# A deformable-sampling vision tower on one core: half of the tokens of an image pair per pipeline step

## The chip, the cores and the metric

The kernel runs on one core of a Trainium2 chip. The metric is device time in microseconds (us), the median of several executions; less is better. Names of engines: PE multiplies matrices, DVE is the vector engine, ACT the scalar engine, POOL issues the indirect gathers, SP the plain transfers.

## What is computed

32 images of 64 channels, 128 x 128 pixels. Each gives 1024 query tokens (a 32 x 32 grid) and a class token. Cut to what matters, the reference is:

```python
q_feat = bilinear_sample(feature_map, grid)            # 4 weighed corners per grid point
off = gelu(layer_norm(q_feat @ W_o1 + b_o1)) @ W_o2 + b_o2   # 8 heads x 2 offsets
sampled = bilinear_sample(feature_map, grid + off)     # 8 points per token, 4 corners each
out = softmax(queries . (sampled @ W_k)) . (sampled @ W_v)   # attention over the 8 points
h = concat(cls_tok, out)
h = h + rwkv(layernorm(h))   # a recurrence over the tokens in order (running max, two sums), then a small ffn
h = h + moe(layernorm(h))    # router picks 1 of 32 experts per token
```

## The kernel before

Two images (a pair) are worked on side by side, in two halves of the 128 partitions where channels lie on partitions. A token tile is 128 tokens; a pair has 16 of them. One core does a pipeline with an iteration per pair. In iteration `it`:

- **preparation** (`q0`, `q1`, one for each image of pair `it+1`): DVE weighs the four corners of every grid point and adds two of the four sums (`grid_corners`, L950 and L952), PE transposes (`qt`, L491), multiplies (`qo`), DVE and ACT do the offset network, `sampling_points` ends it, and `commit_points` (L1002 to L1011) writes the gather's indices and the weights `mix`.
- **sampling** of pair `it`: for each of 16 tiles POOL issues 8 indirect gathers (L453) into a ring of 4 tile slots, DVE weighs the gathered pixels (`weigh`, L1023, two instructions), PE sums and transposes them (`sample`, L516, 16 matmuls), ACT copies the result out (L707), and for every two tiles PE makes keys and values (`project`, L530), DVE makes scores (`score`, L1035) and the weighted values (`attend`, L1051).
- **part 1** (the recurrence and the ffn) of pair `it-1`, and **part 2** (the experts) of the pair before, on tiles of 512 or 1024 columns.

An iteration has 32 slots; a tile is weighed every second slot. Each engine runs its own program, and hand-made tables give the slot of each stage: `SCHEDULE` for PE and the matching ACT work, `VECTOR_AT` for DVE, `SCALAR_AT` for ACT. Inside an engine everything is in program order, so a wait holds up all that stands behind it. `COMMIT_AT = (22, 11)` puts the indices of the next pair's first image at slot 22 and those of a pair's second image at slot 11 of the iteration that samples them. Before a tile, POOL waits for those indices and for the weigh four tiles back:

```python
if n % TILES == 0:
    pool.wait_ge(index_ready.sem, index_ready.at(it, n // TILES + 1))
pool.wait_ge(weighted.sem, weighted.at(it, n - RING + 1))
```

Iterations 0 and 1 and the last ones are written out, 2 to 14 are a loop of 13 turns; a straight start prepares the first pair. The last two iterations sample nothing and have tables of their own (`LAST_...`). The matmuls outside sampling share two accumulator banks, `work_ps`, in turn. The class token is iteration 0's part 1, and the recurrence's state after it is the start for every image (L1125).

Of the kernel before, what the change touches and what calls it, by code (L numbers as in the profile page):

```python
# [14 lines left out]
P = 128  # L15
# [9 lines left out]
PAIR_TILES = 2 * TILES  # L25
# [23 lines left out]

S_GW, S_BASE, S_RANK = 0, TILES * 4, TILES * (4 + 2 * HEADS)  # L50
# [4 lines left out]
SLOTS = 4 * (2 * TILES) // 2  # L55

# [16 lines left out]
]  # L73

VECTOR_AT = {
    "grid_corners0": 2, "moe_input": 3, "mix_input0": 4, "take_logits": 4, "choose": 6, "mix_input1": 7,
    "features0": 7, "normalised0": 9, "running_max": 10, "gelu0": 12, "running_sums": 13, "add_moe0": 13,
    "mixed_sums": 14, "mixed_exponent": 15, "sampling_points0": 15, "mixed": 16, "add_mix": 16, "add_moe1": 19,
    "grid_corners1": 20, "ffn_input": 22, "features1": 24, "normalised1": 25, "gate_exponent": 26, "gelu1": 26,
    "add_ffn0": 30, "add_ffn1": 31, "sampling_points1": 31,  # L80
}
SCALAR_AT = {
    "feature_std0": 6, "update": 10, "gelu_exp0": 10, "output": 10, "mixed_log": 14, "mixed_quotient": 14,
    "feature_std1": 23, "gelu_exp1": 24, "gate": 27,
}


COMMIT_AT = (22, 11)

QUERIES_AT = (17, 1)  # L90

LAST_SCHEDULE = [
# [8 lines left out]
]  # L101
LAST_VECTOR_AT = {
    "mix_input0": 4, "moe_input": 5, "take_logits": 7, "choose": 8, "mix_input1": 12, "running_max": 12,
    "running_sums": 12, "add_moe0": 12, "mixed_sums": 12, "mixed_exponent": 15, "mixed": 15, "add_mix": 15,
    "ffn_input": 17, "add_moe1": 21, "gate_exponent": 26, "add_ffn0": 28, "add_ffn1": 31,
}
LAST_SCALAR_AT = {
    "update": 11, "output": 15, "mixed_log": 15, "mixed_quotient": 16, "gate": 22,
# [4 lines left out]

def work_uses(schedule, parts):

    names = [(part, name) for _, part, group in schedule if part in parts for name in group]
    return {key: n for n, key in enumerate(names)}, len(names)
# [36 lines left out]
def vit_kernel(nc, pixels, grid, cls, weights, vectors, consts, shape_vectors, out):  # L154
    images = out.shape[0]
    pairs = images // 2
    first_looped, last_looped = 2, pairs - 2
    VECTOR_STEPS, SCALAR_STEPS = 97, 18

    all_parts = (1, 2, "q0", "q1")  # L160
    position, per_iteration = {}, {}
    for kind in ((("q0", "q1"), False), ((1, "q0", "q1"), False), (all_parts, False), ((1, 2), False),
                 ((1, 2), True), ((2,), True)):
        position[kind], per_iteration[kind] = work_uses(LAST_SCHEDULE if kind[1] else SCHEDULE, kind[0])

    def parts_of(it):

        if not isinstance(it, int):
            return all_parts
        if it < 0:  # L170
            return ("q0", "q1")
        parts = ((1,) if it <= pairs else ()) + ((2,) if it > 0 else ())
        return parts + (("q0", "q1") if it < pairs - 1 else ())

    def is_last(it):
        return isinstance(it, int) and it >= pairs

    def kind_of(it):
        return parts_of(it), is_last(it)

    def uses_before(it):

        if not isinstance(it, int):
            return (it - first_looped) * per_iteration[all_parts, False] + uses_before(first_looped)
        return sum(per_iteration[kind_of(x)] for x in range(-1, it))

    def bank_of(it, part, name):

        n = position[kind_of(it)][(part, name)]
        if isinstance(it, int):  # L190
            n += uses_before(it)
            return n % 2, n // 2
        before = (it - first_looped) * (per_iteration[all_parts, False] // 2) + uses_before(first_looped) // 2
        return n % 2, before + n // 2

    with ExitStack() as ctx:
# [16 lines left out]
        image_base = sb("image_base", [P, 1])  # L213
# [9 lines left out]
        attended = sb("attended", [P, TILES, 2, C])  # L223
# [13 lines left out]
        queries = sb("queries", [P, 2, TILES, C])  # L237
        index = sb("index", [P, 2, TILES * HEADS], I32)

        h0 = sb("h0", [P, NQ])  # L240
        xc = sb("xc", [P, NQ])
        rs1 = sb("rs1", [P, NQ])
        rs2 = sb("rs2", [P, NQ])
        relu_r = sb("relu_r", [P, NQ])
        x1 = sb("x1", [P, NQ])
        hn = sb("hn", [P, NQ])
        state_o = sb("state_o", [P, NQ + 1])
        state_p = sb("state_p", [P, NQ + 1])
        state_q = sb("state_q", [P, NQ + 1])
        wide = sb("wide", [P, 4, NQ])  # L250
        hidden = wide[:, :, :].rearrange("p a (h n) -> p (a h) n", h=2)

        hm = sb("hm", [P, NQ])
        xm = sb("xm", [P, NQ])
        rm = sb("rm", [P, NQ])
        nm = sb("nm", [P, NQ])
        logits = sb("logits", [P, TILES, 2, EXPERTS])
        logit_top = sb("logit_top", [P, TILES, 2])
        choice = sb("choice", [P, TILES, P])
        choice_t = sb("choice_t", [P, NQ])  # L260
        others_t = sb("others_t", [P, NQ], BF16)
# [5 lines left out]
        mix = ctx.enter_context(nc.psum_tensor("mix", [P, 2, TILES, HEADS, 4], F32))  # L267
# [11 lines left out]
        slot_gathered = [signal(f"slot_gathered{k}", PAIR_TILES // RING * HEADS * 16) for k in range(RING)]  # L279
        tiles_started = signal("tiles_started", PAIR_TILES)  # L280
        weighted = signal("weighted", PAIR_TILES)
        points_full = signal("points_full", PAIR_TILES)
        points_copied = signal("points_copied", PAIR_TILES)
        kv_full = signal("kv_full", 2 * PAIR_TILES)
        scores_ready = signal("scores_ready", TILES)
        probs_ready = signal("probs_ready", TILES)
        values_used = signal("values_used", TILES)
        attended_ready = signal("attended_ready", TILES)
        grid_requested = signal("grid_requested", 2)
        halves_done = signal("halves_done", 2)  # L290
        grid_loaded = signal("grid_loaded", 32)
        grid_summed = signal("grid_summed", 2)
        feature_var = signal("feature_var", 2)
        feature_std = signal("feature_std", 2)
        gelu_arg = signal("gelu_arg", 2)
# [35 lines left out]
        def cols(h):  # L331
            return slice(h * HALF, (h + 1) * HALF)
# [1038 lines left out]
```

## Time and profile before

| | |
|---|---|
| median of the runs | 4018.37 us (4005.41 to 4047.33, 3 runs) |
| the profiled execution | 3999.06 us, span on the core 3997.2 us |
| DVE busy | 2361.9 us, 59% |
| PE busy | 2507.6 us, 63% (weight loads 1550.6 us beside it) |
| POOL busy | 2116.0 us, 53% |
| ACT busy | 1342.5 us, 34% |
| mean granted PE clock | 0.787 of full speed |

No engine is busy all the time, so the waits have to be read. The table of waits says for an engine and a line how long it stood idle just before that instruction and what ended this; "remote" there, and "another core or an unknown queue" in the chain of work that ended last, means that the profile has no event that explains the release. There is only one core here, so the code must say what was waited for. The table by stretches gives the busy time of each engine in a piece of the run, and the timeline the single instructions.

### The profile page before, as it was taken

The numbers are of one execution on the slowest core, as the hardware profiler recorded it, in microseconds if no ns is written. First come the engines' busy times: TensorE is split into PE (matmuls) and PEld (weight loads), VectorE is DVE, ScalarE is ACT, GpSimd is POOL, SyncE is SP. The second block draws the span as 40 slices with busy tenths as digits, with TensorE's granted clock in tenths as the row PEclk, the third lists the DMA queues.
The fourth block names the chain that finished last, engine by engine and source line by source line (L and its number), as shares of the span: only waits on it lengthen the run. The fifth ranks groups of instructions, "written<-read, shape, count | busy, mean of one in ns | idle before, by whom it ended". The sixth has DMA issues, their size and how long they took to land.

```text
span 3997.2 us, 38794 instructions
## 1 busy us (share of the span) xinstructions
PE 2507.6 (63%) x12472; PEld 1550.6 (39%) x12472; DVE 2361.9 (59%) x3121; ACT 1342.5 (34%) x2326; POOL 2116.0 (53%) x2052
## 2 busy tenths in 40 slices
PE   2457556675665757556574755757567574756688
PEld 2334333443433534334342433434334343433343
DVE  3657556674655757456573755757556573755571
ACT  1324223342422424233342422324233242423354
POOL 4464656456465555546555464645646555465500
PEclk6778778787777878777786877878777786877799
DMA  4232322223232232322223232322322223222200
GB/s 130 69 98 72 90 85 74 81 80 96 64 102 67 75 93 72 95 75 76 87 79 95 62 101 63 89 78 75 95 74 77 87 76 87 72 82 82 74 16 11
DMA packets 139147, 315.24 MB, mean 79 GB/s; under 512 B 68896, under 2 KB 69152, under 8 KB 134816
## 3 DMA queue, kind: packets, MB, share of 16 engines
q0 software_dynamic: 98304, 268.57, 23.5%
q1 hardware_dynamic: 40736, 45.58, 3.5%
q14 instruction: 81, 0.66, 0.1%
q8 instruction: 26, 0.43, 0.0%
HBM read 305.62 MB, written 8.40 MB: 79 GB/s over the span
## 4 chain that ended last, share of the span: by engine, by line
another core or an unknown queue 30%; DVE 29%; issue 20%; PE 16%; ACT 5%; DVEq 1%; DMA 0%; ACTq 0%; SPq 0%
DVE weighed L1023 8%; PE work_ps L468 6%; PE points_ps L516 4%; DVE products L1051 3%; DVE scores L1038 2%; DVE products L1035 2%; PE work_ps L497 1%; PE kv_ps L530 1%; PE work_ps L616 1%; PE work_ps L579 1%; DVE state_p L1096 1%; DVE state_o L1083 1%; DVE scores L1058 1%; PE work_ps L609 1%
## 5 line engine op out<-in xcount | busy, mean ns | idle before, releaser
L453 POOL DMA_INDIRECT gathered<-pixels,index x2048 | 2115.8, 1033 | 1695.5 <-DVE weighed L1023 733.5
L516 PE MATMUL points_ps<-c_sb,weighed 128*128 128x128 f32 x4096 | 639.0, 309 | 409.4 <-issue 203.3
L516 PEld LDWEIGHTS points_ps<-c_sb,weighed 128*128 128x128 f32 x4096 | 550.3, 161 | 553.7 <-issue 332.6
L1023 DVE TENSOR_TENSOR weighed<-gathered,mix 128x1024 f32<-128x1024 f32 x512 | 600.4, 1214 | 40.6 <-issue 36.0
L707 ACT ACTIVATE sampled_t<-points_ps 128x512 f32<-128x512 f32 x256 | 153.3, 599 | 1278.9 <-remote 676.4
L1035 DVE TENSOR_TENSOR products<-kv_ps,queries 128x1024 f32<-128x1024 f32 x128 | 156.2, 1220 | 652.6 <-remote 646.9
L530 PE MATMUL kv_ps<-w_sb,sampled_t 64*128 64x128 f32 x4096 | 319.2, 304 | 226.5 <-ACT sampled_t L707 129.7
L468 PE MATMUL work_ps<-hn,w_sb 128*128 128x512 f32 x544 | 339.6, 757 | 120.6 <-issue 58.9
L530 PEld LDWEIGHTS kv_ps<-w_sb,sampled_t 64*128 64x128 f32 x4096 | 280.1, 209 | 293.6 <-issue 137.9
L609 PE MATMUL work_ps<-nm,w_sb 128*128 128x512 f32 x544 | 285.3, 606 | 24.0 <-DVE xm L1186 20.7
L579 PE MATMUL work_ps<-wide,w_sb 128*128 128x512 f32 x272 | 156.7, 730 | 186.7 <-DVE rs L1146 184.9
L1058 DVE TENSOR_REDUCE scores<-products 128x128 f32<-128x1024 f32 x128 | 245.3, 1917 | 0.0
L616 PE MATMUL work_ps<-moe_hidden,w_sb 128*128 128x512 f32 x544 | 239.9, 594 | 0.0
L835 ACT ACTIVATE moe_hidden<-work_ps,v_sb 128x512 f32<-128x512 f32 x272 | 186.7, 687 | 131.5 <-PE work_ps L610 126.4
L468 PEld LDWEIGHTS work_ps<-hn,w_sb 128*128 128x128 f32 x544 | 115.0, 236 | 273.7 <-issue 141.8
L1051 DVE TENSOR_TENSOR products<-kv_ps,probs 128x1024 f32<-128x1024 f32 x128 | 156.0, 1219 | 83.4 <-ACT probs L712 56.0
L468 PE MATMUL work_ps<-rs,c_sb 128*128 128x512 f32 x136 | 92.2, 789 | 123.3 <-ACT rs L728 103.5
L727 ACT ACTIVATE xc<-work_ps 128x512 f32<-128x512 f32 x68 | 40.7, 599 | 376.8 <-remote 369.0
L1146 DVE TENSOR_TENSOR rs<-work_ps,rs 128x512 f32<-128x512 f32 x34 | 23.5, 691 | 240.4 <-remote 212.9
L1161 DVE TENSOR_TENSOR logits<-work_ps,v_sb 128x256 f32<-128x256 f32 x34 | 14.1, 424 | 254.9 <-remote 249.9
L579 PEld LDWEIGHTS work_ps<-wide,w_sb 128*128 128x128 f32 x272 | 62.8, 243 | 258.9 <-issue 238.2
L1038 DVE TENSOR_REDUCE scores<-products 128x128 f32<-128x1024 f32 x128 | 156.1, 1220 | 4.4
(166 smaller groups left out, 3379.8 us busy)
## 6 DMA issues: line engine op xcount, KB each, us to landing
grid_px<-grid SPq DMA_DIRECT2D x32, 1024.0 KB
gathered<-pixels,index POOLq DMA_INDIRECT x2048
out<-rm SPq DMA_DIRECT2D x32, 256.0 KB
w_sb<-weights SPq DMA_DIRECT2D x1, 2176.0 KB, 7.7
moe_hidden<-consts SPq DMA_DIRECT2D x1, 512.0 KB, 8.3
attended<-cls SPq DMA_DIRECT2D x1, 512.0 KB, 12.0
c_sb<-consts SPq DMA_DIRECT2D x1, 192.0 KB, 8.4
s_sb<-shape_vectors SPq DMA_DIRECT2D x1, 96.0 KB, 8.6
```

The costliest lines, as they stand in the source:

```text
L453: pool.indirect_dma_start(gathered[:, n % RING, k * PATCH:(k + 1) * PATCH], None, pixels, bass.IndirectOffsetOnAxis(ap=index[:, n // TILES ...
L468: pe.matmul(bank, lhsT, rhs, start=True, stop=True).then_inc(filled_now, 1)
L516: mm = pe.matmul(points_ps[:, j * P:(j + 1) * P], weighed[:, n % 2, at:at + 2 * C], ident, is_transpose=True, start=(q == 0), stop=(q == 3))
L530: mm = pe.matmul(kv_ps[:, 2 * (n % 2) + e, j * P:(j + 1) * P], sampled_t[rows, n % 2, j, :], w_sb[rows, W_KV, :], start=True, stop=True)
L579: mm = pe.matmul(bank, w(W_DN + k), hidden[:, 4 * h + k, :], start=(k == 0), stop=(k == 3))
L609: pe.matmul(bank, w(W_MU + k), nm[:, cols(h)], start=True, stop=False)
L616: mm = pe.matmul(bank, w(W_MD + k), moe_hidden[:, k, :], start=False, stop=(k == 2 * BLOCKS - 1))
L1023: ins = dve.tensor_tensor(to[:, :, :, e, :], g[:, :, e, :, :], wt[:, :, e, :].unsqueeze(3).broadcast_to([P, HEADS // 2, 4, C]), ALU.mult)
L1035: step(dve.tensor_tensor(products[:, :, :, :], kv[:, :, 0:C].rearrange("p (t k) n -> p t k n", t=2), queries[:, b, t:t + 2, :].unsqueeze(2 ...
L1038: step(dve.tensor_reduce(scores[:, :, :, :].rearrange("p t k h -> p (t k h)"), products[:, :, :, :].rearrange("p t k (h d) -> p (t k h) d" ...
L1051: dve.tensor_tensor(products[:, :, :, :].rearrange("p t k (h d) -> p (t k) h d", h=HEADS), kv[:, :, C:2 * C].rearrange("p k (h d) -> p k h ...
L1058: mark(dve.tensor_reduce(scores[:, :, :, :].rearrange("p t k h -> p t (k h)"), products[:, :, :, :].rearrange("p t k c -> p t c k"), AX_X, ...
```

## The change

The pipeline's step becomes half of the tokens of a pair: 4 tiles of each image, 8 tiles of sampling, 16 slots. There are 34 steps after two preparing ones: 0 and 1 straight, 2 to 29 a loop of 28 turns, 30 to 33 straight, all with one table. Parts 1 and 2 work on tiles of 512 columns once per step; the recurrence is handed from the first half to the second (`states`), or begun anew from `first_states`.

```diff
 SCHEDULE = [
+    (10, "q", ["ht"]), (10, 2, ["md"]), (11, 1, ["wo"]), (11, 1, ["cenf"]), (12, 2, ["out"]), (12, 1, ["varf"]),
...
 VECTOR_AT = {
+    "moe_input": 2, "take_logits": 4, "choose": 4, "features": 6, "mix_input": 6, "commit_first": 6,
...
+GRID_AT = {0: (0, 3), 1: (3, 6), 2: (6, 8)}
-COMMIT_AT = (22, 11)
```

The grid's corners are no longer weighed by DVE but, from step 0 on, by ACT in place, 32 instructions of 64 columns a step, and summed by PE, which transposes both rows of corners into one accumulator (the two preparing steps keep DVE's way):

```diff
+            def weigh_grid(s, first, last):
+                act.wait_ge(turned.sem, turned.at(s + 2, 0))
+                act.wait_ge(grid_loaded.sem, grid_loaded.at(s + 2, 32))
+                for n in range(first, last):
+                    for q in range(4):
+                        px = grid_px[:, n, q * C:(q + 1) * C]
+                        at = T_GW + 4 * (n // 2) + q
+                        ins = act.activation(px, px, ACT.Copy, scale=turning[:, 0, at:at + 1])
...
+                            for y in range(rows):
+                                mm = pe.matmul(bank[:, t * P:(t + 1) * P],
+                                               grid_px[:, 4 * h + t, 2 * y * C:2 * (y + 1) * C], ident,
+                                               is_transpose=True, start=(y == 0), stop=(y == rows - 1))
```

The indices and weights of a step's 8 tiles are written in two pieces of 2 tiles per image, at slots 6 and 14 of the step before; queries are kept one step longer by a second ACT copy (`keep_queries`); what differs between first and second half (corner weights, base points, three flags) lies in `turning`, which DVE rotates by three copies a step (`turn`); an unused turn of a bank (`skip_bank`) keeps the two banks in step; the output has a buffer of its own.

```diff
+            def commit_points(g, k):
+                tiles = slice(2 * k, 2 * (k + 1))
+                for b in range(2):
...
+                    ins = dve.tensor_scalar(index[:, tiles, b, :], rows_of, image_base[:, b:b + 1], None, ALU.add)
+                ins.then_inc(index_ready.sem, 1)
+                dve.wait_ge(weighted.sem, weighted.at(g - 1, STEP_T * (k + 1)))
...
+                step(dve.tensor_scalar(initial, states[:, :, HALF:HALF + 1], turning[:, 0, T_LATER:T_LATER + 1], None,
+                                       ALU.mult))
```

Three places show how the rows of the engines' programs move. The first is ACT around the experts' layernorm (`cenm`: `xm` and `rm`; `varm`: `rm` again, twice), in iteration 1 before:

```order
L727 ACTIVATE xm<-work_ps 128x512
L728 ACTIVATE rm<-work_ps 128x512
L702 ACTIVATE queries<-qo_tmp 128x512
L712 ACTIVATE probs<-scores 128x128
L707 ACTIVATE sampled_t<-points_ps 128x512
L727 ACTIVATE xc<-work_ps 128x512
L728 ACTIVATE rs<-work_ps 128x512
L733 ACTIVATE rm<-work_ps,small 128x512
L735 ACTIVATE rm<-rm 128x512
```

and at the start of step 1 now:

```order
L699 ACTIVATE sampled_t<-points_ps 128x512
L666 ACTIVATE grid_px<-grid_px,turning 128x64 x12
L719 ACTIVATE xm<-work_ps 128x512
L720 ACTIVATE rm<-work_ps 128x512
L666 ACTIVATE grid_px<-grid_px,turning 128x64 x12
L725 ACTIVATE rm<-work_ps,small 128x512
L727 ACTIVATE rm<-rm 128x512
L704 ACTIVATE probs<-scores 128x128
L699 ACTIVATE sampled_t<-points_ps 128x512
L687 ACTIVATE queries<-next_queries 128x512
L666 ACTIVATE grid_px<-grid_px,turning 128x64 x8
```

24 of the 32 corner instructions stand ahead of the row that ends `varm`, whose result DVE's `moe_input` needs at slot 2.

The second is DVE where the gather's indices are written (`index`, `mix`), at slot 11 of iteration 1 before, with the weigh of the seventh tile behind it:

```order
L1061 RECIPROCAL prob_sum<-prob_sum 128x16
L1065 TENSOR_TENSOR attended<-scores,prob_sum 128x2x64
L1002 TENSOR_SCALAR index<-corner,image_base 128x64
L1006 TENSOR_TENSOR mix<-sides 128x64x2 x2
L1011 TENSOR_SCALAR image_base<-image_base 128x1
L1023 TENSOR_TENSOR weighed<-gathered,mix 128x16x64 x2
```

and at slot 6 of step 1 now, behind the weigh of the fourth tile:

```order
L1054 TENSOR_REDUCE top<-scores 128x16
L1056 TENSOR_TENSOR scores<-scores,top 128x128
L1037 TENSOR_TENSOR weighed<-gathered,mix 128x16x64 x2
L1012 TENSOR_SCALAR index<-corner,image_base 128x2x8 x2
L1018 TENSOR_TENSOR mix<-sides 128x32x2 x2
L966 TENSOR_TENSOR feat_a<-qo_tmp,v_sb 128x128
```

These indices are for the next step, four tiles ahead of the weigh that frees their ring slot; before, they came after the ring slot was free.

The third is PE where part 1's output product `wo` (operand `wide`) meets the experts' second product `md` (operands `choice_t`, `moe_hidden`), before:

```order
L530 MATMUL kv_ps<-w_sb,sampled_t 128x128 x16
L516 MATMUL points_ps<-c_sb,weighed 128x128 x16
L468 MATMUL work_ps<-wide,w_sb 128x512 x2
L614 MATMUL work_ps<-choice_t,w_sb 128x512
L616 MATMUL work_ps<-moe_hidden,w_sb 128x512 x8
```

and in step 1 now:

```order
L488 MATMUL points_ps<-c_sb,weighed 128x128 x16
L476 MATMUL work_ps<-c_sb,feat_b 128x128
L578 MATMUL work_ps<-choice_t,w_sb 128x512
L580 MATMUL work_ps<-moe_hidden,w_sb 128x512 x8
L502 MATMUL kv_ps<-w_sb,sampled_t 128x128 x16
L436 MATMUL work_ps<-wide,w_sb 128x512
L436 MATMUL work_ps<-x,c_sb 128x512
```

`wo` stood ahead of `md`; now it stands behind `md` and a `project`.

## Rows read from the trace of the kernel before

**Rows 1.** The page: the chain that ended last, shares of the span by engine.

```profile
another core or an unknown queue 30%; DVE 29%; issue 20%; PE 16%; ACT 5%; DVEq 1%; DMA 0%; ACTq 0%; SPq 0%
```

**Rows 2.** Waits of DVE: us in total, times, longest us.

```profile
DVE products L1035 <- remote: 646.9, 45, 33.6
DVE logits L1161 <- remote: 249.9, 25, 18.3
DVE rs L1146 <- remote: 212.9, 12, 20.6
...
DVE weighed L1023 <- issue: 36.0, 13, 5.1
```

**Rows 3.** Waits of POOL, same columns.

```profile
POOL gathered L453 <- DVE weighed L1023: 733.5, 116, 21.1
...
POOL gathered L453 <- DVE index L1002: 353.6, 17, 36.1
```

**Rows 4.** Stretches: from:to, length, busy us (instructions) per engine, clock, DMA.

```profile
0.00:62.00 62.00, 20.71 (x90) 18.18 (x90) 27.25 (x71) 9.49 (x22) 20.04 (x23) 0.75 0.44 147
...
1733.00:1972.00 239.00, 148.58 (x766) 92.13 (x766) 145.22 (x192) 79.93 (x139) 131.76 (x128) 0.79 0.28 81
...
3840.00:3997.00 157.00, 126.22 (x336) 52.52 (x332) 51.50 (x62) 80.51 (x128) 0.00 (x0) 0.94 0.03 7
...
1545.00:1568.00 23.00, 19.91 (x97) 12.44 (x98) 18.41 (x27) 14.54 (x26) 0.00 (x0) 0.85 0.02 6
...
1617.00:1641.00 24.00, 4.41 (x24) 2.76 (x21) 5.70 (x5) 0.60 (x1) 18.52 (x19) 0.61 0.35 103
```

**Rows 5.** Timeline, one long wait of DVE: start us, us, what, idle before.

```profile
1390.86 0.95 POOL L453 DMA_INDIRECT gathered<-pixels,index  x1 [0.30 <-issue]
...
1392.03 2.08 PE L530 MATMUL kv_ps<-w_sb,sampled_t 64*128 64x128 f32 x16 [6.48 <-ACT sampled_t L707]
...
1414.59 0.95 POOL L453 DMA_INDIRECT gathered<-pixels,index  x1 [0.30 <-issue]
1417.41 1.22 DVE L1035 TENSOR_TENSOR products<-kv_ps,queries 128x1024 f32<-128x1024 f32 x1 [26.42 <-remote]
```

**Rows 6.** Timeline around slot 11 of one loop turn.

```profile
1568.35 0.94 POOL L453 DMA_INDIRECT gathered<-pixels,index  x1 [23.63 <-DVE index L1002]
...
1568.43 2.06 PE L530 MATMUL kv_ps<-w_sb,sampled_t 64*128 64x128 f32 x32
...
1571.37 4.03 PE L616 MATMUL work_ps<-moe_hidden,w_sb 128*128 128x512 f32 x9
```

**Rows 7.** DVE groups: shapes, count, busy us, mean ns, idle before.

```profile
L1023 DVE TENSOR_TENSOR weighed<-gathered,mix 128x1024 f32<-128x1024 f32 x512 | 600.4, 1214 | 40.6 <-issue 36.0 <-DMA gathered<-pixels,index 2.9
...
L950 DVE TENSOR_TENSOR grid_px<-grid_px,s_sb 128x2048 f32<-128x2048 f32 x32 | 73.1, 2285 | 0.2
...
L952 DVE TENSOR_TENSOR grid_px<-grid_px 128x1024 f32<-128x1024 f32 x32 | 39.2, 1225 | 1.1
...
L1130 DVE TENSOR_TENSOR x<-x,work_ps 128x512 f32<-128x512 f32 x34 | 23.4, 687 | 67.5 <-PE work_ps L468 59.3 <-issue 8.1
...
L1011 DVE TENSOR_SCALAR image_base<-image_base 128x1 f32<-128x1 f32 x32 | 4.8, 149 | 0.0
```

**Rows 8.** ACT groups, same columns.

```profile
L707 ACT ACTIVATE sampled_t<-points_ps 128x512 f32<-128x512 f32 x256 | 153.3, 599 | 1278.9 <-remote 676.4 <-PE points_ps L516 533.6 <-issue 67.7
...
L683 ACT ACTIVATE hid_t<-work_ps 128x128 f32<-128x128 f32 x32 | 8.7, 271 | 4.8 <-PE work_ps L504 4.4 <-remote 0.4
...
L691 ACT ACTIVATE feat_r<-feat_r 128x8 f32<-128x8 f32 x32 | 6.7, 209 | 1.0
```

**Rows 9.** Timeline at loop edges: POOL's next turn, PE's sample, DVE's next turn.

```profile
947.12 0.95 POOL L453 DMA_INDIRECT gathered<-pixels,index  x1 [0.30 <-issue]
...
1015.14 1.91 PE L516 MATMUL points_ps<-c_sb,weighed 128*128 128x128 f32 x16
...
1020.04 2.35 DVE L1023 TENSOR_TENSOR weighed<-gathered,mix 128x1024 f32<-128x1024 f32 x2 [2.46 <-issue]
```

More of the change, by code:

```diff
@@ L175, in is_last @@
[L175 to L191, printed above, removed]
+    halves = images
@@ L192, in bank_of, with uses_before @@
+    def uses_before(s):
+        if not isinstance(s, int):
+            return (s - first_looped) * per_step[all_parts] + uses_before(first_looped)
+        return sum(per_step[parts_of(x)] for x in range(-2, s))
+    def bank_of(s, part, name):
+        n = position[parts_of(s)][(part, name)]
+        if isinstance(s, int):
+            n += uses_before(s)
             return n % 2, n // 2
-        before = (it - first_looped) * (per_iteration[all_parts, False] // 2) + uses_before(first_looped) // 2
@@ L439, in _, with one_step @@
+            with sp.Fori(first_looped // 2, (last_looped + 1) // 2) as pair:
+                for h in range(2):
+                    one_step(2 * pair + h, pair, h)
+            for s in range(last_looped + 1, halves + 2):
+                one_step(s, s // 2, s % 2)
+            sp.wait_ge(written.sem, written.at(halves, 32))
         @block.gpsimd
         def _(pool):
-            def iteration(it):
-                if not samples_in(it):
+            def one_step(s):
+                if not samples_in(s):
@@ new lines, in skip_bank, with one_step @@
+            def skip_bank(s):
+                k, before = bank_of(s, "all", "spare")
+                pe.wait_ge(bank_read[k].sem, before)
+                pe.sem_inc(bank_full[k].sem, 1)
+                pe.sem_inc(bank_read[k].sem, 1)
+            def one_step(s):
+                for j in range(SLOTS):
+                    if samples_in(s) and j % 2 == 0:
+                        sample(s, j // 2)
+                    if samples_in(s) and j % 4 == 3:
+                        project(s, j // 4)
+                    for part, names in stages(s, j):
+                        if part == 1:
+                            part1(s, names)
+                        elif part == 2:
+                            part2(s, names)
+                        elif part == "q":
+                            prepare(s, names[0])
+                        else:
+                            skip_bank(s)
@@ L841, in iteration, with part2 @@
-            def iteration(it):
-                parts = parts_of(it)
-                scalar_at = LAST_SCALAR_AT if is_last(it) else SCALAR_AT
+            def part2(s, names):
+                run, name = s - 1, names[0]
+                if name == "cenm":
+                    centered(s, 2, "cenm", xm, rm)
+                if name == "varm":
+                    inverse_stds(s, 2, "varm", rm, stds_m.sem)
+                if name == "one":
+                    bank, done = full(act, s, 2, "one")
+                    act.activation(choice_t[:, :], bank, ACT.Copy)
+                    act.activation(others_t[:, :], bank, ACT.Identity, bias=minus1_col).then_inc(done, 1)
+                if name.startswith("mu"):
+                    for use in names:
+                        k = int(use[-1])
+                        bank, done = full(act, s, 2, use)
+                        at = V_MB1 + k % BLOCKS
+                        act.activation(moe_hidden[:, k, :], bank, ACT.Relu, bias=v_sb[:, at:at + 1]).then_inc(done, 1)
+                if name == "out":
+                    bank, done = full(act, s, 2, "out")
+                    act.wait_ge(written.sem, written.at(run, 0))
+                    act.activation(out_sb[:, :], bank, ACT.Copy).then_inc(done, 1)
@@ L852, in iteration @@
-                    for part, names in stages(it, j):
+                        if j >= 4 and samples_in(s):
+                            exponentials(s, j // 4 - 1)
+                        elif j < 4 and 1 in parts and not (isinstance(s, int) and s == 0):
+                            exponentials(s - 1, STEP_T - 1)
+                    if samples_in(s) and j % 2 == 0:
+                        copy_points(s, j // 2)
+                    if samples_in(s) and j == SCALAR_AT["queries"]:
+                        commit_queries(s)
@@ L1188, in iteration, with add_moe @@
-            def iteration(it):
-                parts = parts_of(it)
-                first = isinstance(it, int) and it == 0
-                vector_at = LAST_VECTOR_AT if is_last(it) else VECTOR_AT
+            def add_moe(s):
+                bank, done = full(dve, s, 2, "md")
+                dve.scalar_tensor_tensor(xm[:, :], bank, 0.0, hm[:, :], ALU.max, ALU.add).then_inc(done, 1)
+            preparation = (("features", features), ("normalised", normalised), ("gelu", gelu))
+            mixing = (("mix_input", mix_input), ("running_max", running_max), ("running_sums", running_sums),
+                      ("mixed_sums", mixed_sums), ("mixed_exponent", mixed_exponent), ("mixed", mixed),
+                      ("add_mix", add_mix), ("ffn_input", ffn_input), ("gate_exponent", gate_exponent),
+                      ("add_ffn", add_ffn))
@@ L1192, in iteration, with one_step @@
+            choosing = (("moe_input", moe_input), ("take_logits", take_logits), ("choose", choose),
+                        ("add_moe", add_moe))
+            def one_step(s):
+                parts = parts_of(s)
+                commits = not isinstance(s, int) or s < halves - 1
                 for j in range(SLOTS):
-                    if samples_in(it) and j % 2 == 0:
-                        weigh(it, j // 2)
+                    if samples_in(s) and j % 2 == 0:
+                        weigh(s, j // 2)
@@ new lines, in one_step @@
+                    if commits and j == VECTOR_AT["commit_first"]:
+                        commit_points(s + 1, 0)
+                    if commits and j == VECTOR_AT["commit_second"]:
+                        commit_points(s + 1, 1)
+                        next_images(s)
+                    for part, group in (("q", preparation), (1, mixing), (2, choosing)):
+                        for name, stage in group:
+                            if part in parts and j == VECTOR_AT[name]:
+                                stage(s)
@@ L1252, in _ @@
+                    if "q" in parts and j == VECTOR_AT["sampling_points"]:
+                        sampling_points(s)
+                    if 1 in parts and j == VECTOR_AT["turn"]:
+                        turn(s)
+            for s in (-2, -1):
+                grid_corners(s)
+                for name, stage in preparation:
+                    stage(s)
+                sampling_points(s)
+                if s == -2:
                     commit_points(0, 0)
-            all_iterations(dve, iteration, vector_steps)
+                    commit_points(0, 1)
+                turn(s)
```

985 lines of the change are left out of this document (445 added, 540 removed), and 23 rows, old and new, of tables (LAST_SCHEDULE, SCHEDULE).

## The prediction

> **What bounds the kernel now.** I read the page's chain first, then the waits of DVE, those of POOL, a table of stretches, and the timeline of one long wait. The reader is to see first that no engine fills the span: the largest share of the chain, 30%, has no releaser in the profile, and DVE follows with 29% [rows 1]. A loop turn (one pair) takes 239 us; DVE works 145.2 us of it and stands for 93.8 us [rows 4]. Its three large unexplained waits add up to 646.9 + 249.9 + 212.9 = 1109.7 us, over 16 pairs 69.4 us each [rows 2]. All three lines wait for PE by the code: for keys and values, for the router's product, for the ffn's last product. In one such wait PE's record shows the product begun at 1392.0, DVE begins only at 1417.4, and in between POOL issues gathers without a pause, the last at 1414.6 to 1415.5 [rows 5]. So PE's results count late while POOL issues back to back, and arrive some 1.9 us after it stops. The stretches say the same: with POOL idle PE did 97 matmuls in 23 us, with POOL issuing all through 24 in 24 us [rows 4]. Why this is so the profile does not say; I use only that it is so.
>
> POOL needs 19 gathers in 23.73 us [rows 5], 1.25 us each, 160 us for the 128 of a pair. The other 79 us of a turn are pauses. Of these 733.5 / 16 = 45.8 us wait for a weigh and 353.6 / 16 = 22.1 us for indices [rows 3]. The second kind comes in one lump: at slot 11 POOL has stood 23.63 us [rows 6], since the fourth tile's ring slot was free long before the indices were written. Behind it POOL issues in one burst to catch up, and the stretch with 24 matmuls lies in that burst.
>
> **The change, part by part.**
>
> *DVE's own work.* Gone: the corners, (73.1 + 39.2) / 16 = 7.0 us a pair [rows 7]. Added: each 1024-column instruction becomes two of 512 columns, 2 x 687 - 1214 = 160 ns more [rows 7], for some 17 of them (products, three scans, the choice's five at 512 that become 256) about 2.5 us; the indices and weights in eight and eight small instructions instead of two and four, about 1.7 us; six copies and four state instructions, about 2.2 us. The small ones are estimates, between 149 ns for one column and 687 ns for 512 [rows 7]: 0.15 to 0.3 us each. Together that is 5 to 8 us, and with the 7.0 gone nothing within 2 us: 72.6 us a step.
>
> *ACT.* 32 instructions of 64 columns lie between the 8-column one at 209 ns and the 128-column one at 271 ns [rows 8]; I take 240, 7.7 us a step. With the second copy of the queries and the split 1024s, ACT goes from 79.6 / 2 = 39.8 to about 49 us a step [rows 4]: covered by far as a sum. As a place it isn't.
>
> *Chain waits of DVE in a step.* At slot 2 `moe_input` needs `varm`. ACT copies `sampled_t` once PE has sampled (2.4 us of weigh and 1.9 of PE [rows 7, 9]), does 12 corners (2.9), the two `cenm` copies (1.2), 12 more corners (2.9) and two instructions of `varm` (1.3): done about 13.3 us into the step. DVE is there after weigh, score (about 3.2) and weigh, at 7.9: a wait of 5.4 us. Without the corners it would be nothing. Behind it stand `attend` and the third weigh. At slot 11 `add_mix` needs `wo`, and PE does sample (1.9), `md` (18 records, of which 9 take 4.03 us [rows 6]: 7.7), `project` (2.1 [rows 6]) and `wo` (1.0) first, 13 us with `ht`; DVE arrives after two products of 0.69 and `attend` (4.1), about 6: 7 us. In the same way I count 4.5 us at slot 7 (the offset network's deviation behind k, v, r on ACT), 3 at slot 12 (`ffn_input`) and 3 in all at slots 8, 10, 15: 23 us. These are estimates; before, all such waits were 93.8 - 69.4 = 24 us for two steps' work.
>
> *A step with no late results* would take 72.6 + 23 + about 1 of issue: 97 us. Before, the same reckoning gives 239 - 69.4 = 170 us a pair.
>
> *POOL and the late results.* A step needs 80 us of issue, unchanged. `commit_points` is now four tiles ahead, at slots 6 and 14, so the index wait and the burst behind it go. The late results are bounded from below by nothing (97 us a step) and from above by what they are now, 34.7 us a step (132). What decides is how long POOL pauses per tile, since a pause lets PE catch up. Before it was (239 - 160 - 22.1) / 16 = 3.6 us without the lump and 4.9 with it. A step with 3.6 us per tile takes 80 + 8 x 3.6 = 108.5 us; with 4.9, 119.5 us. I take 112: nearer to the first, because the lump goes, and above it, because the waits at slots 2 and 11 gather pauses in lumps again and PE has 8 more transposes a step (1 us of the 1.91 for 16 [rows 9]). The late results then cost 15 us a step.
>
> *Start and end.* The first weigh comes at about 62 us [rows 4]; the first step prepares as much as an image did, so 62 stays. After the last sampling 157 us remain [rows 4]: an iteration of parts 1 and 2 and one of part 2 at full width. At half width exactly half would be 78 us; the dependent chain of fixed costs does not halve, so I take 100. Bounds 78 and 115.
>
> *Loop edges.* DVE stands 2.46 us at a turn's edge [rows 9], 36.0 us in 13 cases [rows 2]. POOL's first gather of a turn stands 0.30 us [rows 9], as between any two: its loop is short. DVE's loop falls from 308 rows of program to 182. Bounds for 27 edges: nothing, or 2.8 us each, 76 us. I take nothing, as for the shorter program.
>
> The Trainium skill ("Runtime: NRT & Kernel Launch", Instruction fetch mechanics) says that a taken branch to a page of program outside the window held by the engine waits until that page is fetched. DVE's row agrees that an edge can cost; POOL's shows one that does not. By the rule with all edges paid the sum would be 76 us longer; by the rows I leave it out, and it is a rival below.
>
> **Sum.** 62 + 32 x 112 + 100 = 3746 us of span, against 3997.2; with the 1.9 us around it 3748. The median stands at 4018.37 / 3999.06 = 1.005 of its own profiled run, so 3765.
>
> **The rivals.**
>
> *Late results stay.* DVE waits for PE at six places in each step, and each is as exposed as before: 34.7 us on top of 97, 132 us a step, 62 + 32 x 132 + 100 = 4386, about 4410: slower. For it: PE's load per pair is not smaller, POOL's neither. Against it: the lump and its burst go, and POOL pauses 2.1 us per tile even without late results, against 0.6 before (170 - 160 over 16 tiles). It decides from 120 us a step, that is when 23 of the 35 us stay. Chance 0.26, spread from 121 us a step up.
>
> *POOL's pace is the pace.* If a tile needs its 4.9 us of pause whatever its cause, a step takes 119.5 us, 62 + 3824 + 100 = 3986, about 4005: no change. For it: turns before keep to 238 to 239 us. Chance 0.13.
>
> *Edges paid.* 27 x 2.8 us more than forecast: 3822, about 3842. The rule above speaks for it, POOL's row against it. Chance 0.07.
>
> *Late results vanish.* 100 us a step: 3362, about 3380. For it: 2.1 us of pause per tile is about the 1.9 us that the results took to arrive. Against it: that is a mean, and a burst needs only a few uneven tiles. Chance 0.06.
>
> *The forecast*, 106 to 117 us a step, 3570 to 3925: chance 0.48.
>
> **How the numbers follow.** A change of about 1% is what a measurement of this kernel can tell from none. Faster by more than that: 0.48 + 0.07 + 0.06 = 0.61. Same: 0.13. Slower: 0.26. The range reaches to half of the first rival (125 us a step: 4162, about 4185, say 4190) and leaves the last one out below; its low end is 104.5 us a step, 3506 and so about 3520. Left out are 0.13 above and 0.06 below, and a little of the forecast.
>
> **What would show it.** Right: POOL waits next to nothing for indices; the unexplained waits of DVE for PE fall below 600 us; `nm` waits about 5 us for `rm` and `x` about 7 for `wo` each step; ACT's corners take 0.24 us each; steps follow at 112 us; 100 us lie behind the last gather; DVE's edges cost nothing. Wrong: unexplained waits at 1000 us or more, steps of 120 us, or a chain wait that is much larger than counted, most likely where ACT's queue is long.

## The result and the profile after

The changed kernel takes 4279.51 us (median of 10 runs, 4272.05 to 4286.17) where the kernel before takes 4020.28 us (10 runs): a ratio of 1.0644, 95% interval 1.0618 to 1.0669. It is slower by 6.4%, and above the range forecast (3520 to 4190 us). The profiled execution has a span of 4275.6 us against 3997.2.

The chain that ended last, in the page of the changed kernel (shares of the span by engine), against [rows 1]:

```profile
PE 40%; issue 27%; DVE 19%; ACT 8%; another core or an unknown queue 5%; DVEq 0%; DMA 0%; ACTq 0%; SPq 0%
```

The share without a releaser has fallen from 30% to 5%, and PE's has risen from 16% to 40%: most of DVE's waits now end, by the record, with an instruction of PE or ACT. That does not mean that PE was at work all the time before it, as the step below shows. The waits of DVE (us in total, times, longest us), against [rows 2]:

```profile
DVE logits L1171 <- PE work_ps L560: 492.7, 30, 17.2
DVE nm L1167 <- issue: 191.8, 28, 7.0
DVE x L1145 <- PE work_ps L436: 181.8, 33, 6.3
DVE rs L1159 <- PE work_ps L546: 135.0, 17, 10.2
DVE hn L1149 <- ACT rs L727: 117.8, 20, 6.4
DVE rs L1159 <- remote: 117.4, 16, 9.0
DVE wide L1138 <- ACT hn L798: 113.3, 26, 4.6
...
DVE logits L1171 <- remote: 38.0, 2, 19.3
DVE products L1048 <- PE kv_ps L502: 37.5, 1, 37.5
```

The wait for keys and values, 646.9 us before, has nearly gone: 37.5 us, once. In its place stand a wait of 16.6 us a step for the router's product ((492.7 + 38.0) / 32) and a row of waits of 4 to 8 us a step: for the experts' layernorm (`nm`), for `wo` (`x`), for `varf` (`hn`), for the recurrence's quotient (`wide`) and for the ffn's last product (`rs`). The waits of POOL, against [rows 3]:

```profile
POOL gathered L421 <- DVE weighed L1037: 1432.5, 161, 16.9
...
POOL gathered L421 <- DVE index L1012: 36.4, 1, 36.4
```

POOL waits for indices only at the start, as forecast, and twice as long as before for a weigh (1432.5 us instead of 733.5). One step in the timeline (start us, us, what, idle before):

```profile
2002.10 2.35 DVE L1037 TENSOR_TENSOR weighed<-gathered,mix 128x1024 f32<-128x1024 f32 x2 [0.71 <-DVE turning L948]
2004.51 3.67 PE L488 MATMUL points_ps<-c_sb,weighed 128*128 128x128 f32 x16 [9.25 <-DVE weighed L1037]
2005.37 0.95 POOL L421 DMA_INDIRECT gathered<-pixels,index  x1 [11.00 <-DVE weighed L1037]
...
2008.79 2.96 ACT L666 ACTIVATE grid_px<-grid_px,turning 128x64 f32<-128x64 f32 x12
...
2014.63 3.62 PE L488 MATMUL points_ps<-c_sb,weighed 128*128 128x128 f32 x16
...
2016.84 0.69 DVE L1167 TENSOR_TENSOR nm<-xm,rm 128x512 f32<-128x512 f32 x1 [6.99 <-issue]
...
2030.64 0.60 ACT L699 ACTIVATE sampled_t<-points_ps 128x512 f32<-128x512 f32 x1 [13.64 <-remote]
...
2031.29 2.08 PE L502 MATMUL kv_ps<-w_sb,sampled_t 64*128 64x128 f32 x16 [11.41 <-issue]
...
2034.09 0.95 POOL L421 DMA_INDIRECT gathered<-pixels,index  x1 [0.30 <-issue]
...
2040.51 0.42 DVE L1171 TENSOR_TENSOR logits<-work_ps,v_sb 128x256 f32<-128x256 f32 x1 [17.00 <-PE work_ps L560]
...
2049.42 0.94 POOL L421 DMA_INDIRECT gathered<-pixels,index  x1 [14.39 <-DVE weighed L1037]
```

The reader sees a circle. POOL has stood 11.0 us; then three weighs free three ring slots, and it issues 24 gathers without a pause from 2005.4 to 2035.0. PE sampled the second tile by 2018.3, but ACT gets the result only at 2030.6, with no releaser in the profile and three gathers of the burst still to come. PE, whose next instruction needs ACT's copy, stands 11.4 us; the router's product, behind it on PE, ends at 2040, and DVE has stood 17 us. So no weigh comes, and POOL stands 14.4 us before the next tile. The next step's first weigh is at 2130.22 (the row repeats with the same 0.71): a step takes 128.1 us. Two stretches of it (columns as in [rows 4]), the second behind the burst:

```profile
2021.00:2041.00 20.00, 4.79 (x28) 4.62 (x29) 2.97 (x5) 3.54 (x11) 10.69 (x12) 0.52 0.28 83
2041.00:2065.00 24.00, 19.77 (x124) 13.27 (x122) 19.04 (x36) 15.73 (x30) 7.75 (x8) 0.98 0.16 44
```

POOL issues through the first 14 us of the first stretch; in the second it rests until 2049.4 and then issues 8 gathers. PE does 28 matmuls in the first, at a granted clock of 0.52, about 1.2 GHz, half of the full one, and 124 in the second, at nearly the full 2.4 GHz.

### The profile page after: what moved, and what is told of

It is laid out like the page before. It is cut to its first block, busy times and chain, and to the rows that moved or that the text cites. A ratio compares the mean times of both kernels' runs of the same rounds, so it can differ in the third digit from the quotient of the medians.

```text
span 4275.6 us, 42006 instructions
## 1 busy us (share of the span) xinstructions
PE 2593.5 (61%) x12612; PEld 1676.1 (39%) x12612; DVE 2346.8 (55%) x3698; ACT 1571.2 (37%) x3451; POOL 1970.5 (46%) x2052
## 4 chain that ended last, share of the span: by engine, by line
PE 40%; issue 27%; DVE 19%; ACT 8%; another core or an unknown queue 5%; DVEq 0%; DMA 0%; ACTq 0%; SPq 0%
PE points_ps L488 12%; PE work_ps L436 8%; DVE weighed L1037 7%; PE work_ps L580 5%; PE kv_ps L502 4%; PE work_ps L461 2%; PE work_ps L560 2%; PE work_ps L546 2%; PE work_ps L574 2%; PE work_ps L469 1%; ACT grid_px L666 1%; PE work_ps L578 1%; DVE products L1048 1%; DVE states L1100 1%
## 5 line engine op out<-in xcount | busy, mean ns | idle before, releaser
L421 POOL DMA_INDIRECT gathered<-pixels,index x2048 | 1970.3, 962 | 2138.6 <-DVE weighed L1037 1432.5
L488 PE MATMUL points_ps<-c_sb,weighed 128*128 128x128 f32 x4096 | 717.5, 348 | 762.2 <-DVE weighed L1037 703.5
L488 PEld LDWEIGHTS points_ps<-c_sb,weighed 128*128 128x128 f32 x4096 | 652.9, 185 | 943.7 <-DVE weighed L1037 815.9
L502 PE MATMUL kv_ps<-w_sb,sampled_t 64*128 64x128 f32 x4096 | 303.0, 300 | 365.9 <-issue 268.7
L502 PEld LDWEIGHTS kv_ps<-w_sb,sampled_t 64*128 64x128 f32 x4096 | 268.5, 205 | 432.2 <-issue 325.0
L436 PE MATMUL work_ps<-hn,w_sb 128*128 128x512 f32 x528 | 302.9, 707 | 84.0 <-issue 42.0
L1171 DVE TENSOR_TENSOR logits<-work_ps,v_sb 128x256 f32<-128x256 f32 x33 | 14.0, 424 | 530.8 <-PE work_ps L560 492.7
L666 ACT ACTIVATE grid_px<-grid_px,turning 128x64 f32<-128x64 f32 x960 | 238.2, 338 | 3.4 <-issue 3.4
L436 PEld LDWEIGHTS work_ps<-hn,w_sb 128*128 128x128 f32 x528 | 97.1, 215 | 257.2 <-issue 194.0
L560 PE MATMUL work_ps<-w_sb,nm 128*128 128x128 f32 x264 | 81.3, 409 | 186.1 <-issue 181.4
L1048 DVE TENSOR_TENSOR products<-kv_ps,queries 128x1024 f32<-128x1024 f32 x128 | 156.0, 1219 | 43.0 <-PE kv_ps L502 37.5
L1159 DVE TENSOR_TENSOR rs<-work_ps,rs 128x512 f32<-128x512 f32 x33 | 22.8, 692 | 252.4 <-PE work_ps L546 135.0
L580 PEld LDWEIGHTS work_ps<-moe_hidden,w_sb 128*128 128x128 f32 x528 | 104.8, 199 | 136.7 <-issue 136.7
```

Source lines behind the costliest of these rows:

```text
L421: pool.indirect_dma_start(gathered[:, n % RING, k * PATCH:(k + 1) * PATCH], None, pixels, bass.IndirectOffsetOnAxis(ap=index[:, n // 2, n ...
L436: pe.matmul(bank, lhsT, rhs, start=True, stop=True).then_inc(filled_now, 1)
L488: mm = pe.matmul(points_ps[:, j * P:(j + 1) * P], weighed[:, n % 2, at:at + 2 * C], ident, is_transpose=True, start=(q == 0), stop=(q == 3))
L502: mm = pe.matmul(kv_ps[:, 2 * (n % 2) + e, j * P:(j + 1) * P], sampled_t[rows, n % 2, j, :], w_sb[rows, W_KV, :], start=True, stop=True)
L560: mm = pe.matmul(bank[:, t * P:(t + 1) * P], nm[:, t * P:(t + 1) * P], w(W_RT), start=True, stop=True)
L580: mm = pe.matmul(bank, w(W_MD + k), moe_hidden[:, k, :], start=False, stop=(k == 2 * BLOCKS - 1))
```

## The experiments

Ratios are to the kernel before, run on the same chip; the changed kernel's is 1.064.

**What the gathers cost, and what the order of stages costs without them.** Four kernels issue only a part of each tile's 8 gathers; the rest of each ring slot is set to zero once by DVE at the start and stays so. Half of them in the changed kernel:

```diff
-                    for k in range(HEADS):
+                    for k in range(HEADS // 2):
...
-                dve.wait_ge(slot_gathered[r].sem, slot_gathered[r].at(s, (n // RING + 1) * HEADS * 16))
+                dve.wait_ge(slot_gathered[r].sem, slot_gathered[r].at(s, (n // RING + 1) * (HEADS // 2) * 16))
```

> The changed kernel with POOL issuing 4 of the 8 gathers of each tile (the other half of each ring slot stays zero, so that part of the sampled points is left out). POOL then needs 40 us of issue a step instead of 80. Theory chain: what the change lost are waits between stages inside a step (nm, x, hn, wide, rs), which do not depend on the gathers: only the router's wait of 16.9 us and a part of the last product's 7.7 go, a step of 128.6 us becomes about 105 us, some 3500 us in all. Theory late results: nearly all waits of DVE for PE beyond those forecast come from gathers: a step falls to 97 us or less, 3260 us or less in all.

Measured: 3615.51 us. From one step's first weigh to the next, 2008.94 and 2118.29 in its timeline, are 109.4 us. So 18.7 us a step go with half of the gathers, and 109 stay: more than either theory said (105, and 97 or less), and nearer to theory chain.

The same edit in the kernel before:

> The kernel before with 4 of the 8 gathers of each tile left out in the same way. Both theories: the 69.4 us of unexplained waits per pair go, a turn of 238.8 us becomes about 170, about 2950 us in all. If a turn stays above 200 us, these waits are not due to the gathers. Beside the changed kernel with half of the gathers it shows what the order of stages costs by itself: theory chain says two steps of it (about 210 us) against one turn here (about 170), theory late results says about equal.

Measured: 2671.70 us, less than both theories said. Two turns' starts in its timeline, and its first waits of DVE:

```profile
1453.75 2.35 DVE L1024 TENSOR_TENSOR weighed<-gathered,mix 128x1024 f32<-128x1024 f32 x2 [2.54 <-issue]
...
1607.66 2.35 DVE L1024 TENSOR_TENSOR weighed<-gathered,mix 128x1024 f32<-128x1024 f32 x2 [2.47 <-issue]
```

```profile
DVE x L1131 <- PE work_ps L468: 54.9, 29, 4.3
DVE xm L1187 <- PE work_ps L616: 51.2, 3, 21.9
DVE weighed L1024 <- issue: 30.0, 13, 2.6
DVE products L1052 <- ACT probs L712: 21.0, 21, 4.3
```

A turn takes 153.9 us, and a stretch of 1000 us of this kernel shows DVE busy for 935.65: it stands some 10 us a turn. The order of stages before hides nearly all of its chain; two steps of the changed kernel take 219 us with half of the gathers, 65 us more. This is the result that decides. To see whether the chain of the changed kernel is really free of the gathers, one gather of eight:

> The changed kernel with 1 of the 8 gathers of each tile, the other seven eighths of each ring slot zero and so left out. POOL needs 10 us of issue a step. Theory chain: the 33 us of waits between stages that stood with half of the gathers have nothing to do with gathers and stay, a step stays within 4 us of the 108.8 us with half of them, 3480 to 3640 us. Theory late results: with half of the gathers PE was still late, and a step falls below 100 us, 3350 us or less.

```profile
DVE nm L1168 <- ACT rm L727: 218.2, 33, 7.0
DVE x L1146 <- PE work_ps L436: 164.7, 33, 6.3
DVE hn L1150 <- ACT rs L727: 157.8, 33, 6.4
DVE rs L1160 <- PE work_ps L546: 152.1, 33, 9.3
DVE wide L1139 <- ACT hn L798: 143.7, 33, 4.5
DVE x L1087 <- ACT rs L748: 61.6, 33, 6.8
DVE feat_b L975 <- ACT feat_r L676: 47.7, 32, 1.6
DVE feat_c L986 <- ACT feat_c L681: 34.8, 31, 1.2
```

Measured: 3526.05 us, 105.8 us a step (first weighs at 2060.32 and 2166.13). The eight waits above are 980.6 us, 29.7 us a step; in 1100 us DVE is busy 748.82, so it stands 33.8 us of each step. Theory chain held. The router's wait, the largest with all gathers, is not among them. The kernel before was not run with one gather of eight.

**The parts of the chain, one by one.** Later corners:

```diff
-    (4, 1, ["in"]), (4, "q", ["qo0", "qo1"]), (5, 1, ["cena"]), ...
+    (4, 1, ["in"]), (5, "q", ["qo0", "qo1"]), (5, 1, ["cena"]), ...
-GRID_AT = {0: (0, 3), 1: (3, 6), 2: (6, 8)}
+GRID_AT = {2: (0, 4), 3: (4, 8)}
```

(`qt` goes from slot 3 to 4 with it.)

> The changed kernel with ACT's 32 corner instructions at slots 2 and 3, behind the experts' layernorm, and the transposes that need them at slot 4. Theory chain: DVE's wait for nm (7.0 us a step) goes to 1 us or less and a step falls from 128.6 to about 123 us, ratio to the kernel before 1.02. Rival, absorbed: the router's product is late until POOL's burst of 24 gathers ends, so its wait of 16.9 us grows by what nm gives back: 127 us or more, ratio 1.055 or more.

Measured: ratio 1.0857 (1.0800 to 1.0913), slower still. Its waits of DVE:

```profile
DVE logits L1171 <- PE work_ps L560: 400.3, 21, 20.4
DVE rs L1159 <- PE work_ps L546: 277.8, 27, 13.7
DVE logits L1171 <- remote: 219.0, 11, 20.5
...
DVE feat_b L974 <- ACT feat_r L676: 106.4, 29, 6.2
...
DVE nm L1167 <- ACT rm L727: 64.5, 19, 6.2
...
DVE nm L1167 <- issue: 45.0, 14, 3.4
DVE rs L1159 <- remote: 44.5, 6, 8.0
```

`nm` waits 3.3 us a step instead of 6.6, so the corners did hold it; the router's wait grew from 16.6 to 19.4 and the last product's (`rs`, over 32 steps) from 7.9 to 10.1, and `feat_b` waits 106.4 us for ACT instead of 49.9. The gain was absorbed, as the rival said, and these three lines grew by more than `nm` gave back; why they did is not shown.

PE's `wo` ahead of `md` (`out` goes to slot 14 and `add_moe` to 13 with it):

```diff
-    (10, "q", ["ht"]), (10, 2, ["md"]), (11, 1, ["wo"]), (11, 1, ["cenf"]), (12, 2, ["out"]), (12, 1, ["varf"]),
+    (10, "q", ["ht"]), (11, 1, ["wo"]), (11, 1, ["cenf"]), (12, 1, ["varf"]), (12, 2, ["md"]),
```

> The changed kernel with PE's wo, cenf and varf ahead of md, add_moe at slot 13 and out at 14. Theory chain: the waits of x for wo (5.6 us) and of hn for varf (5.6 us) in slots 11 and 12 fall to about 4 together, a step to about 122 us, ratio 1.01. Rival: md's 7.2 us now stand ahead of the gate's and the up products and the last product's wait (7.7 us) takes up what they give back: 127 us or more, ratio 1.055 or more.

Measured: ratio 1.0623 (1.0573 to 1.0674), no change. The wait of `x` fell to 101.2 us in all (3.1 a step), `hn` kept its own, and `xm` now waits 95.5 us for `md` instead of 21.9: moved, not removed, though not to the last product, as the rival had it (`rs` 207.4 us instead of 252.4).

Corners on DVE again:

```diff
-                    if "q" in parts and j in GRID_AT:
-                        weigh_grid(s, *GRID_AT[j])
+                    if "q" in parts and j == 2:
+                        grid_corners(s)
```

> The changed kernel with the grid's corners weighed by DVE again (slot 2, behind nm, 3.5 us of DVE work a step), no corner instructions on ACT and one transpose instead of two per tile. Theory chain: nm's wait of 7.0 us falls to about 1 and DVE pays 3.5: a step of about 126 us, ratio 1.045. Theory corners, that the moved corners made the kernel slower: 122 us or less, ratio 1.01 or less. Absorbed: 128 us or more.

Measured: ratio 1.0639 (1.0608 to 1.0670), the changed kernel's own, as the last of the three said. `nm` waits 3.5 us a step and so gave back 3.1, about what DVE's corners cost. So in this kernel the part of the change that moved the corners to ACT and PE is worth nothing either way; what made the kernel slower is the rest, the half step with its table.

To see whether late results took these gains up, both edits of order again with half of the gathers:

> The changed kernel with 4 of the 8 gathers of each tile (half of the sampled points left out), later corners and wo ahead of md. With all gathers both edits gave nothing. If they do shorten the chain and late results took the gain up, it must show here: nm from 7.0 to below 4, x and hn from 12.2 to about 8, a step from 108.8 to about 102 us, 3400 us. If the chain itself only moves its waits: 107 us or more, 3560 us or more.

Measured: 3536.97 us against 3615.51 for half of the gathers alone, 2.2% less or about 2.5 us a step (1.6% less as ratios to the kernel before, since the two ran on different chips). Of the 7 expected about a third came: `nm` and `x` gave back what they should (83.9 us in 25 cases, 70.3 in 33), and `xm` (107.6), `feat_a` (59.6) and `products` for `probs` (48.8) took most of it. So the waits move even with few late results: neither theory's number was met.

**POOL's bursts.** POOL waits also for PE's sampling of the tile four back:

```diff
                     pool.wait_ge(weighted.sem, weighted.at(s, n - RING + 1))
+                    pool.wait_ge(points_full.sem, points_full.at(s, n - RING + 1))
```

> The changed kernel, POOL also waiting, before the gathers of a tile, until PE's sampling of the tile four back has counted. Theory bursts: the 24 gathers issued without a pause at each step's start make PE's results late; with the extra wait POOL pauses between tiles, the router's wait (16.9 us) falls below 8 us and a step from 128.6 to about 118 us, 3940 us in all. Rival: the load as a whole makes them late, and the wait only moves: 127 us or more a step, 4230 us or more.

Measured: ratio 1.0300 (1.0250 to 1.0349) against 1.064: faster by 3.2% than the changed kernel, and between the two theories (3940 us would be 0.98, 4230 us 1.05). The router's wait, `logits`, is gone from the long ones, 1.9 us a step:

```profile
DVE rs L1160 <- remote: 263.4, 29, 10.8
DVE hn L1150 <- ACT rs L728: 218.7, 33, 7.6
DVE x L1146 <- PE work_ps L437: 204.6, 32, 6.7
DVE nm L1168 <- ACT rm L728: 155.0, 24, 7.0
DVE feat_b L975 <- ACT feat_r L677: 152.8, 28, 11.9
```

But only 4 us of its 16.6 a step are gained; `feat_b`, `rs`, `hn` wait longer. So in the order as it stands the router's wait goes with the burst, and most of it moves.

The index lump, in the kernel before:

```diff
-COMMIT_AT = (22, 11)
+COMMIT_AT = (22, 3)
```

> The kernel before with the second image's indices written at slot 3 instead of slot 11. Theory lump, on which the forecast rested: POOL's 22.1 us a pair of waiting for indices and the burst behind it cost time; without them a turn falls by 8 us or more, 3890 us or less. Rival: POOL is never what DVE waits for, its pauses only move to the waits for a weigh, and the late results come as before: within 1% of 4018 us.

Measured: ratio 0.9749 (0.9706 to 0.9792). The lump costs time, 0.0251 x 4020 / 16 = 6.3 us a pair, less than the 8 or more of the theory and more than the 1% of the rival. POOL's wait for indices falls from 353.6 to 37.1 us, and most of that moves to waits for a weigh (980.6 us instead of 733.5):

```profile
POOL gathered L453 <- DVE weighed L1023: 980.6, 134, 20.9
...
POOL gathered L453 <- DVE index L1002: 37.1, 1, 37.1
```

The extra wait in the kernel before, alone (its expectation knew the ratio of the run after it, 0.906) and with the earlier indices:

> The kernel before with POOL's extra wait for PE's sampling alone, the indices at slot 11 as they were. If the earlier indices (ratio 0.975 alone) and the extra wait add up to the 0.906 of both, this alone stands at 0.93, about 3740 us on a chip where the kernel before takes 4020. If the extra wait works only without POOL's pause for indices, because that pause and the extra waits leave POOL too little time, it stands at 0.97 or more.

Measured: ratio 0.9271 (0.9211 to 0.9330), what adding up asks for.

> The kernel before with the second image's indices at slot 3 and POOL also waiting until PE's sampling of the tile four back has counted. Bursts: the extra wait cuts what is left of long bursts, as it gave the changed kernel 2.5 us a step; a turn falls from 234.6 to about 229 us, 3860 us on a chip where the kernel before takes 4020, ratio 0.96. Rival: the weighs stand far enough apart already, and the ratio stays at 0.975 within 0.005.

Measured: 3650.50 us, ratio 0.9059 (0.9025 to 0.9093): more than expected, and 0.9749 x 0.9271 = 0.904, so the two add up. Its waits of DVE, against [rows 2]:

```profile
DVE products L1036 <- remote: 417.5, 38, 13.2
...
DVE logits L1162 <- remote: 82.0, 11, 14.0
```

The unexplained waits of the three lines are 417.5 + 82.0 + 42.5 (`rs`) = 542 us instead of 1109.7. This version beats both kernels, by one line and one number, with the step of a whole pair. Its turn is still about 215 us in its timeline, 61 more than with half of the gathers: most of what late results cost is left. The last trial put all three edits into the changed kernel:

> The changed kernel with later corners, wo ahead of md and POOL's extra wait for PE's sampling together. If the waits between stages and the bursts are the two causes, and their parts add up: 128.6 - 6 (nm) - 7 (wo, varf) - 3 (bursts) = about 113 us a step, 3780 us, ratio 0.94. If the waits only move from stage to stage: 123 us or more, ratio 1.02 or more.

Measured: ratio 1.0643 (1.0612 to 1.0674), and so worse than the extra wait alone: there the waits only move. The router's is back at 12 us a step:

```profile
DVE logits L1172 <- remote: 369.3, 31, 12.5
```

Counting POOL's rows shows how far bursts go as a cause. The table has the share of all gathers that stand in bursts of 24 or more without a pause of over 1 us:

| kernel | in long bursts | ratio |
|---|---|---|
| before | 80% | 1 |
| before, earlier indices | 68% | 0.975 |
| before, extra wait | 36% | 0.927 |
| before, both | 15% | 0.906 |
| changed | 39% | 1.064 |
| changed, extra wait | 2% | 1.030 |
| changed, all three edits | 2% | 1.064 |

In the kernel before the time falls with the long bursts. In the changed kernel, which has one such burst a step, it does not: without any after the start the router can wait 12 us all the same. That the load as a whole makes results late, the rival of the extra wait, is not refuted.

## Why the prediction was wrong

The steps that held: DVE's own work (72.6 us a step forecast, 72.23 us in a stretch of 128.1 us); ACT's corners (240 ns each forecast, 12 in 2.96 us); POOL's wait for indices; the loop's edges, where DVE stands 0.71 us instead of 2.5, so that the rival with paid edges fell (whether because the program is shorter, no run shows); the end, where the last step with sampling ends at 4169.6 and 106 us follow (100 forecast). Start and steps come to 57 and 32 x 128.5 us. The sum was right in all but the 112. Of that, 72.6 + 23 + 1 + 15, the step of 128.1 us shows 72.2 of work, 33.6 without late results (105.8 - 72.2) and 22.3 of late results: two terms failed, the chain by some 10 us and the late results by 7.

**The chain waits of a step were mis-sized: 23 us forecast, 34 measured** (one gather of eight). By stage, from its rows over 33 steps: `nm` 6.6 (5.4 forecast), `x` for `wo` 5.0 (7), slot 7 1.4 (4.5), `hn` 4.8 (3), and for the rest, where I had put 3 in all (slots 8, 10 and 15), `rs` 4.6, `wide` 4.4 and `feat_c` 1.1; `x` for the first layernorm, 1.9, I had not counted. The large stages were about right; many small ones were left too small. For `nm` I had taken 1.9 us for PE's sampling at the start of the step, as in [rows 9]; it took 3.67.

**What I set them against was wrong too.** I took the 24 us a turn that DVE stood beyond the three unexplained waits [rows 2, 4] for the chain of the kernel before, and so thought that 23 us a step, 46 a pair, cost 22 more. With half of the gathers the kernel before shows a turn of 153.9 us with some 10 of standing, the edge among them. Most of the rest of the 24 were waits for ACT that went with the gathers too. Before:

```profile
DVE x L1074 <- ACT rs L758: 76.3, 13, 49.2
...
DVE products L1051 <- ACT probs L712: 56.0, 26, 5.0
...
DVE hn L1135 <- ACT rs L735: 49.4, 11, 23.9
```

With half of the gathers these are 20.6, 21.0 and 6.7 us. So the true bill of the half step is 2 x 109.4 - 153.9 = 65 us a pair with half of the gathers in both; with the one gather of eight, run for the changed kernel alone, 2 x 105.8 - 153.9 = 58.

**The late results did shrink, but less than forecast.** They cost 239 - 153.9 = 85 us a pair before, 69.4 by my count, and 128.1 - 105.8 = 22.3 us a step after, 45 a pair, where I had put 15 a step. The failing step is the one that reckoned with POOL's mean pause per tile: I held 3.6 us to be enough. The changed kernel pauses (128.1 - 80) / 8 = 6.0 us per tile and is late all the same, so the mean pause does not set the lateness. I had written that the chain's waits would gather the pauses in lumps and had allowed 3.5 us a step for it; in the step shown pauses of 11.0 and 14.4 us do stand around 24 gathers. That these lumps are the whole reason is not shown: taking the long bursts out gave back 4 us a step at most. Nor did results wait there until POOL stopped, as I had read from [rows 5]: ACT's copy came 4.4 us before the burst ended.

Together, by these numbers: 58 us a pair lost in the chain, 40 won on late results, 18 net, and 16 x 18 = 288 us against 278 between the two spans. With half of the gathers as the base on both sides it is 65 lost and 48 won. The first rival came closest in its number per step (132) but not in its reason: it held that late results stay as they are, and they nearly halved. That the lump of POOL's index wait costs time was right, but it costs 6.3 us a pair, where the forecast's two paces (119.5 and 108.5 us a step) lie 22 us a pair apart, and the kernel before could have it away without the half step.

What stays open: why PE's results count late while POOL issues gathers (no row shows what they wait for), whether their number or their bursts matter more, and where exactly the waits go that the edits of order free in the changed kernel. Whether another table would hide the chain of a half step was tried with these edits only.

## What to carry to other kernels

A pipeline's step of half the work has as many hand-overs between engines as the whole one, and half of the other work to hide each of them behind: count the chain per step, and measure it with the suspected other cost taken away, before setting it against the waits of a profile. Waits in a profile that have one common cause do not only stand on the lines that name it: here waits for ACT went with the gathers as well. And where one engine's issuing slows another, the mean pause tells too little; a wait that spreads the bursts costs one line and was worth 7.3% in one kernel, 3.2% in the other and nothing beside two further edits, so it has to be tried in each.

## What was not expected of the hardware

One more wait for POOL made the kernel before faster by 7.3% (ratio 0.9271) without removing any work; POOL stood less in all, 1463.2 us before its gathers instead of 1695.5.

PE's lateness and its clock go together in the step shown: 28 matmuls in 20 us at a granted clock of 0.52, against 124 in 24 us at 0.98 just after. The 16 transposes that take 1.91 us in [rows 9] took 3.67 us at 2004.5, after PE had stood 9.25 us, and 3.62 us at 2014.6. This is not the gathers' doing alone. With one gather of eight the first sampling of a step takes as long, after PE has stood 7.83 us and at a granted clock of 0.50 (2058 to 2067):

```profile
2062.73 3.67 PE L488 MATMUL points_ps<-c_sb,weighed 128*128 128x128 f32 x16 [7.83 <-DVE weighed L1038]
```

So PE, held back, does its next work at half of the clock in these two places, and some of the chain's price in the changed kernel may be this. How much, no run separates.
